# Token statistics sent as rows, and half of h built inside the FFN

## The edit

The statistics of all tokens (SR, 128 by 48) are transposed by TensorE in attention step 2, copied to 48 rows of SBUF by VectorE and sent to st_sc by one SyncE DMA. Of the eight units of h, four are built in the output projection; units 4 to 7 are cut in pieces and built in FFN steps 1 to 12, one in three steps, in buffers of their own, and written to h_sc from there. ScalarE's pieces of the four units that stay stand behind other tiles than before, and the first FFN weights are loaded after units 2 and 3. The normalization of token block 3 comes later in VectorE's order.

```diff
+RS_O = 18944
-XR_O = 16384
+XR_O = [16384, 15360]
+XH_O = 14336
+TH_O = 18432
+HSTEP = {1: 4, 4: 5, 7: 6, 10: 7}
...
+        def hx(n, o, w):
+            return rw(XD_O[n % 2] + o, w) if n < 4 else rx(ZA_O + o, w)
...
+                if u == 3:
+                    sync.wait_ge(rcp, 1)
+                    sync.dma_start(out=st_sc.rearrange("k (i r) -> (k i) r", r=P),
+                                   in_=RW[0:48, RS_O:RS_O + P]).then_inc(st2, 16)
...
-                        sync.wait_ge(st2, 48)
-                    else:
-                        sync.wait_ge(hmu, 4)
+                        sync.wait_ge(st2, 16)
...
-            for n in range(8):
-                if n + 1 < 8:
+            for j in range(2):
+                sync.wait_ge(pst[0][j], 16 * (NPAIR // 2))
+            for n in range(4):
+                if n + 1 < 4:
                     keep_2x(n + 1)
-                if n >= 4:
+                if n + 2 < 4:
+                    load_h(n + 2)
+                if n >= 2:
                     sync.wait_ge(hlo, n + 1)
-                    sync.dma_start(out=h_sc[n - 4], in_=XB[:, 7168 * (n % 2):7168 * (n % 2) + 7168]
-                                   ).then_inc(hos, 16)
-                if n + 2 < 8:
-                    load_h(n + 2)
-                if n >= 6:
-                    for j in range(2):
-                        sync.wait_ge(pst[0][j], 16 * (NPAIR // 2))
-                    load_w1(n - 6)
+                    sync.wait_ge(h2s, 16 * 4)
+                    load_w1(n - 2)
...
+                if g in HSTEP:
+                    if HSTEP[g] > 4:
+                        keep_h(HSTEP[g] - 1)
+                    load_h(HSTEP[g])
+                if g == 13:
+                    keep_h(7)
...
+                if g - 1 in HSTEP:
+                    keep_2x(HSTEP[g - 1])
...
-                if u == 3:
-                    gpsimd.wait_ge(rst, 4)
-                    with nc.allow_non_contiguous_dma(reason="token statistics to rows"):
-                        for k in range(3):
-                            gpsimd.dma_start(
-                                out=st_sc[k].rearrange("(i r) -> r i", r=P),
-                                in_=SR[:, 16 * k:16 * k + 16]).then_inc(st2, 16)
             p_lo(NU - 1)
             h_sub(0)
             h_sub(1)
-            for n in range(8):
+            for n in range(4):
                 h_lo(n)
-                if n + 2 < 8:
+                if n + 2 < 4:
                     h_sub(n + 2)
...
                 for q in range(1, 4):
                     y_lo(g, q)
+                if g in HSTEP:
+                    h_sub(HSTEP[g])
+                if g - 2 in HSTEP:
+                    h_lo(HSTEP[g - 2])
...
-                if u == 0:
-                    row_norm(3)
                 o_lo(u)
                 if u < 2:
                     x_lo(u + 2)
-            for n in range(8):
-                h_unit(n)
+                if u == 0:
+                    row_norm(3)
+                if u == 2:
+                    vector.wait_ge(rsd, 1)
+                    vector.tensor_copy(RW[0:48, RS_O:RS_O + P], bank(6, 0, P)[0:48, :]
+                                       ).then_inc(rcp, 1)
+            for n in range(4):
+                for j in range(2):
+                    h_2x(n, j)
+                vector.drain()
+                for j in range(2):
+                    h_mul(n, j)
+                h_affine(n)
+                h_xlo(n)
+                h_sums(n)
...
+                    if g - 1 in HSTEP:
+                        n = HSTEP[g - 1]
+                        if r in (1, 3):
+                            h_2x(n, r // 2)
+                        if r in (5, 7):
+                            vector.wait_ge(h2x, n + 1)
+                            h_mul(n, (r - 5) // 2)
+                        if r == 9:
+                            h_affine(n)
+                    if g - 2 in HSTEP:
+                        n = HSTEP[g - 2]
+                        if r == 3:
+                            h_xlo(n)
+                        if r == 7:
+                            h_sums(n)
...
-                if i in (6, 9, 12, 15, 18, 21, 24, 27):
-                    h_x(i // 3 - 2)
-                if i in (7, 10, 13, 16, 19, 22, 25, 28):
-                    h_t(i // 3 - 2)
+                if i in (7, 11, 17, 22):
+                    h_x((i - 6) // 5)
+                if i in (9, 13, 19, 24):
+                    h_t((i - 8) // 5)
...
-                scalar.wait_ge(hlo, 8)
+                scalar.wait_ge(hlo, 4)
...
+                if g - 1 in HSTEP:
+                    h_x(HSTEP[g - 1])
+                if g - 2 in HSTEP:
+                    h_t(HSTEP[g - 2])
...
+                if u == 3:
+                    tensor.wait_ge(rcp, 1)
...
+                if u == 2:
+                    tensor.wait_ge(rst, 4)
+                    tensor.transpose(bank(6, 0, P)[0:48, :], SR[:], ident[:]).then_inc(rsd, 1)
```

More of the change, by code:

```diff
@@ L259, in po, with h_op @@
             return HB[:, a:a + n]
+        def hx(n, o, w):
+            return rw(XD_O[n % 2] + o, w) if n < 4 else rx(ZA_O + o, w)
+        def h_op(n):
+            if n < 4:
+                a = HB[:, 7168 * n:7168 * n + 7168]
+                return a[:, 0:1536], a[:, 1536:3584], a[:, 3584:5120], a[:, 5120:7168]
+            return (HB[:, 2 * XH_O:2 * XH_O + 1536], WB[:, 2 * TH_O:2 * TH_O + 2048],
+                    HB[:, 2 * XH_O + 1536:2 * XH_O + 3072], XB[:, 2 * ZA_O:2 * ZA_O + 2048])
         def rt(b, tt):
@@ L294, in build_nc @@
         rst = sem("rst")
+        rsd = sem("rsd")
+        rcp = sem("rcp")
         st2 = sem("st2")
@@ L466, in load_h @@
                         sync.wait_ge(dd, NU)
-                        sync.wait_ge(st2, 48)
-                    else:
-                        sync.wait_ge(hmu, 4)
+                        sync.wait_ge(st2, 16)
                     for j in range(3):
                         sync.dma_start(
-                            out=rw(XR_O + 1024 * j, 1024),
+                            out=rw(XR_O[H] + 1024 * j, 1024),
                             in_=st_sc[j:j + 1, 1024 * H:1024 * H + 1024]
@@ L479, in load_h @@
                     sync.wait_ge(wlo, NCH)
-                else:
+                elif n < 4:
                     sync.wait_ge(hlo, n - 1)
-                d = XD_O[n % 2]
+                elif n > 4:
+                    sync.wait_ge(hos, 64 * (n - 4))
                 src = xt.rearrange("(j k r) t -> k r j t", j=2, k=4)[k]
                 t = 1024 * H
-                sync.dma_start(out=rw(d + 512, 1024).rearrange("r (j t) -> r j t", j=2),
+                sync.dma_start(out=hx(n, 512, 1024).rearrange("r (j t) -> r j t", j=2),
                                in_=src[:, :, t:t + 512]).then_inc(hxl[n % 2], 16)
-                sync.dma_start(out=rw(d, 3072).rearrange("r (j w) -> r j w", j=2)[:, :, 0:512],
-                               in_=src[:, :, t + 512:t + 1024]).then_inc(hxl[n % 2], 16)
+                sync.dma_start(
+                    out=hx(n, 0, 3072).rearrange("r (j w) -> r j w", j=2)[:, :, 0:512],
+                    in_=src[:, :, t + 512:t + 1024]).then_inc(hxl[n % 2], 16)
             def keep_2x(n):
@@ L492, in keep_2x, with keep_h @@
                 sync.wait_ge(h2x, n + 1)
-                sync.dma_start(out=r_sc[H, k], in_=rw(XD_O[n % 2] + 2048, 2048)
-                               ).then_inc(h2s, 16)
+                sync.dma_start(out=r_sc[H, k], in_=hx(n, 2048, 2048)).then_inc(h2s, 16)
+            def keep_h(n):
+                sync.wait_ge(hlo, n + 1)
+                o = 0
+                for a, w in zip(h_op(n), (1536, 2048, 1536, 2048)):
+                    sync.dma_start(out=h_sc[n - 4][:, o:o + w], in_=a).then_inc(hos, 16)
+                    o += w
             def load_w1(g):
@@ L529, in load_2x @@
                 nt, blk = z_tile(k)
+                if k == 0:
+                    sync.wait_ge(h2s, 16 * 4 * (H + 1))
                 if 16 * H + k >= 1:
@@ L559, in _ @@
                 sync.wait_ge(pst[1][j], 16 * (NPAIR // 2))
-            sync.wait_ge(h2s, 16 * 8)
             sync.wait_ge(wod, 32)
@@ L575, in _ @@
                 if g == NSUB - 1:
-                    sync.wait_ge(hos, 16 * 4)
+                    sync.wait_ge(hos, 64 * 4)
                     for m in range(7):
@@ L642, in h_sub @@
             def h_sub(n):
-                d = XD_O[n % 2]
                 gpsimd.wait_ge(hxl[n % 2], 32 * (n // 2 + 1))
                 gpsimd.wait_ge(hrl, 48 * (n // 4 + 1))
-                a = rw(d + 512, 1024).rearrange("r (j t) -> r j t", j=2)
-                b = rw(d, 3072).rearrange("r (j w) -> r j w", j=2)[:, :, 0:512]
+                a = hx(n, 512, 1024).rearrange("r (j t) -> r j t", j=2)
+                b = hx(n, 0, 3072).rearrange("r (j w) -> r j w", j=2)[:, :, 0:512]
                 for j, t in ((0, a), (1, b)):
-                    m = rw(XR_O + 512 * j, 512).unsqueeze(1).broadcast_to([P, 2, TB])
```

(59 more changed lines are left out.)

## What the kernel has to compute

```python
xn = layernorm(x)
q, k, v = xn @ Wq.T, xn @ Wk.T, xn @ Wv.T
s = (phi(q) . sum_t(phi(k) v^T)) / (phi(q) . sum_t(phi(k)) + 1e-6) @ Wo.T
h = layernorm(xn) * gamma + beta
w1, w2 = (fc1_q - 128) * fc1_scales, (fc2_q - 128) * fc2_scales
f = xn + 0.5 * (silu(h @ w1 + b1) @ w2 + b2)
out = x + s * silu(f)
```

## Where the time went without the edit

| what | before |
|---|---|
| time, median of 3 (lowest, highest) | 2547.13 us (2382.16, 2585.31) |
| the profiled execution's own time, its span | 2394.73 us, 2393.2 us |
| spans of the eight cores | 2353.9 to 2393.2 us |
| TensorE busy | 2181.3 us, 91% of the span |
| VectorE, GpSimd, ScalarE busy | 1083.6, 647.2, 524.9 us |
| TensorE's share of the chain that ended last | 76% |

### Its profile

One profiled execution on the slowest core, in us unless ns is written; L12 is line 12 of the kernel. 1 busy time (PEld: TensorE's weight loads), 2 busy tenths in 40 slices (PEclk: granted clock), 3 DMA queues, 4 the chain that ended last, 5 costly groups with the idle time before them and its releaser, 6 DMA issues.

```text
span 2393.2 us, 33298 instructions; the slowest of 8 cores (2353.9 to 2393.2 us)
## 1 busy us (share of the span) xinstructions
PE 2181.3 (91%) x11728; PEld 1158.7 (48%) x11728; DVE 1083.6 (45%) x1695; ACT 524.9 (22%) x762; POOL 647.2 (27%) x429
## 2 busy tenths in 40 slices
PE   3889399999999988863999999999999999999997
PEld 2556267667667653321444444444444444444443
DVE  6634233543543544664344444443434444444447
ACT  2232132333333421211211111111111111211112
POOL 1033244543553743342101110111112222221113
PEclk9889699999999999986999999999999999999999
DMA  6139986785886896647312231312532333422153
GB/s 179 36 97 146 124 218 145 195 208 147 208 210 165 200 261 179 149 131 201 130 73 97 76 111 62 110 54 97 154 115 83 133 126 130 146 92 106 49 163 115
DMA packets 98194, 324.33 MB, mean 136 GB/s; under 512 B 9456, under 2 KB 16880, under 8 KB 96496
## 3 DMA queue, kind: packets, MB, share of 16 engines
q1 hardware_dynamic: 93280, 313.78, 47.5%
q10 hardware_dynamic: 4608, 8.39, 1.0%
q0 software_dynamic: 144, 0.02, 0.0%
HBM read 236.15 MB, written 86.01 MB: 135 GB/s over the span
## 4 chain that ended last, share of the span: by engine, by line
PE 76%; DMA 8%; DVE 5%; DVEq 2%; another core or an unknown queue 2%; ACT 2%; issue 2%; POOL 2%; SPq 1%; POOLq 0%; ACTq 0%
PE PS L1243 23%; PE PS L1244 23%; PE PS L1245 23%; DMA RW<-xt 4%; PE PS L1341 2%; DMA w_sc<-RH 2%; PE PS L1348 1%; DVEq L882 1%; PE PS L1305 1%; PE PS L1325 1%; DMA RW<-w_sc 1%; DMA RW<-wv 1%; PE PS L1395 1%; PE PS L1313 1%
## 5 line engine op out<-in xcount | busy, mean ns | idle before, releaser
L1243 PE MATMUL PS<-RW,RX 128*128 128x512 bf16 (+1 forms) x1536 | 529.7, 345 | 2.2 <-ACT RH L1084 1.8
L1244 PE MATMUL PS<-RW,RX 128*128 128x512 bf16 (+1 forms) x1536 | 529.5, 345 | 0.0
L1245 PE MATMUL PS<-RW,RX 128*128 128x512 bf16 (+1 forms) x1536 | 529.3, 345 | 0.0
L967 DVE TENSOR_TENSOR RX<-PS,RX 128x512 f32<-128x512 f32 x360 | 248.8, 691 | 418.8 <-PE PS L1245 418.4
L690 POOL TENSOR_TENSOR RW<-RW 128x512 bf16<-128x512 f32 x128 | 151.8, 1188 | 915.9 <-ACT RW L1219 915.9
L1243 PE MATMUL PS<-RH,RW 128*128 128x512 bf16 x896 | 340.6, 380 | 25.6 <-DMA RW<-w_sc 25.6
L1243 PE MATMUL PS<-RX,RW 128*128 128x512 bf16 x768 | 300.6, 391 | 55.0 <-ACT RH L1112 50.0
L1244 PE MATMUL PS<-RH,RW 128*128 128x512 bf16 x896 | 340.6, 380 | 0.0
L1245 PE MATMUL PS<-RH,RW 128*128 128x512 bf16 x896 | 340.4, 380 | 0.0
L1213 ACT ACTIVATE RW<-RW,b1s 128x512 f32<-128x512 f32 x128 | 92.3, 721 | 958.2 <-DVE RW L987 958.2
L1244 PE MATMUL PS<-RX,RW 128*128 128x512 bf16 x768 | 300.2, 391 | 0.0
(11 more groups left out here) (111 smaller groups left out, 2128.8 us busy)
## 6 DMA issues: line engine op xcount, KB each, us to landing
RW<-w_sc SPq DMA_DIRECT2D x32, 1792.0 KB, 10.8
RX<-w_sc SPq DMA_DIRECT2D x32, 1024.0 KB, 6.6
RW<-fq SPq DMA_DIRECT2D x47, 512.0 KB, 11.1
RW<-fs SPq DMA_DIRECT2D x47, 512.0 KB, 13.4
w_sc<-RH SPq DMA_DIRECT2D x20, 896.0 KB, 7.7
w_sc<-RW SPq DMA_DIRECT2D x12, 896.0 KB, 5.9
w_sc<-RH SPq DMA_DIRECT2D x20, 512.0 KB, 6.7
RH<-fq SPq DMA_DIRECT2D x17, 512.0 KB, 8.2
```

Of the source, the lines that this page charges most:

```text
L967: vector.tensor_tensor(z, src, z, ALU.add).then_inc(zev, 1)
L1243: tensor.matmul(out, lh, rh_, start=start, stop=False)
L1244: tensor.matmul(out, lh, rl, start=False, stop=False)
L1245: return tensor.matmul(out, ll, rh_, start=False, stop=stop)
```

## A guess before measuring

The prediction took TensorE to set the end, with time to win only where it idles. From 2394.7 us it took 45 for the statistics and 60 for the projection, added 8 for stalls: about 2297 us, range 2262 to 2460.

## Timing with the edit

The kernel now needs 5.0% less time.

| what | before | after |
|---|---|---|
| time, median (lowest, highest) | 2464.64 us (2375.69, 2585.31), 4 runs | 2258.95 us (2254.56, 2387.05), 4 runs |
| the profiled execution's own time | 2394.73 us | 2260.34 us |
| ratio, 95% interval | | 0.9495 [0.9457, 0.9532] |
| TensorE busy, share of the span | 2181.3 us, 91% | 2153.2 us, 95% |
| first loads of the statistics' rows (h begins) | 904.8 us | 851.6 us |

The profiled executions differ by 134.4 us. The trace after lacks some matmuls (11532 stand beside 11729 weight loads), so its 2153.2 us of TensorE are a little low.

What follows compares the result with a forecast made beforehand.

Steps and rivals of the forecast that it cites:

- The two places of gain: Where TensorE idles: the stretch while the statistics are scattered, 45 us, and the output projection, about 60 us.
- The statistics: Attention steps: one DMA of rows replaces three GpSimd DMAs, saving a 43 us wait and 2 us for the clock.
- The projection: Output projection: of 75.6 us of TensorE waits for evictions and weights, 20 stay; 5 added for clock, about 60 gained.
- The 20 us: Output projection: the part of 75.6 us of waits left for the first units, whose loads and chain do not change.
- The clock: TensorE's granted clock: 2 us gained in the statistics' stretch and 5 us in the output projection.
- The moved units: FFN: four units use VectorE's free time but stand in the engines' instruction orders, adding 8 us of new stalls.
- The route that would have cost the gain: FFN: each of twelve steps with h work holds TensorE's banks for 9 us; all given back, about 2400 us.

## Afterwards

### Why the prediction was right in direction and its gain 38 us too small

Forecast were 2297 us, and 2258.95 were measured, 3 us below the range, which began at 2262. As a ratio to the kernel before, the forecast was 0.959 (2297 of 2394.7) and 0.9495 was measured. The two places of gain were named rightly; each was larger than the sum had it, and the term that was furthest off is the output projection's.

**The main cause** is that two things which kept TensorE idle were taken away: a jam of the DMA engines in the attention steps, worth 49 us, and a chain of eight serial units of h that outlasted the output projection, worth about 76 us. With the single-element DMAs alone put back the changed kernel took 2308 us instead of 2259; with all eight units alone put back it took 2329 and 2341 us. These two kernels, each with the other half of the change and the later normalization, took 0.9665 and 0.9777 of the time before. The product of the two ratios is 0.945, beside the 0.9495 [0.9457, 0.9532] of both halves together: the two gains about add up, and neither needs the other.

**The statistics: 45 us forecast, 53 measured, and one step misread.** The prediction saw ScalarE stand still between two activations with no engine as the cause and read it as ScalarE's own transfers, held up behind the four-byte writes. The hold-up is right, but ScalarE issues no transfers there. Its waits in the trace before, from 200 to 300 us, say what it stood for:

```profile
ACT RW L1043 <- DMA RW<-wq: 48.0, 1, 48.0
```

It waited for the next chunk of Wq, which it has to cast and which comes in its order ahead of the k rows. That load, issued by SyncE, took 62.2 us to land, beside 14.1 us in the changed kernel. The transfers of 200 to 290 us in the kernel before, in 40 slices (busy tenths of the DMA engines; GB/s):

```profile
DMA  0307997999996999999897699399696389998999
GB/s 11 117 7 315 274 169 153 160 211 157 22 11 8 11 13 11 10 9 13 8 10 9 11 20 27 15 86 33 20 93 16 18 260 246 202 223 268 206 235 184
```

From slice 11 on the engines are about as busy as before and move 8 to 27 GB/s for 36 us, 14 on average, and another 13 us pass before the rate is back. 6144 elements of four bytes, 24.6 KB in all, did this. It is the form of the transfer and not GpSimd's queue: with the same elements issued by SyncE the kernel took 2310 us. A reader of the profile learns that a stop "with no engine" in the chain is to be looked up in the waits of the engine that stopped, where the transfer is named. Here the misread step did no harm to the size: the wait for the k rows fell by 44.0 us, and 43 had been taken off. Of the 8 us that were missed, about 4 are TensorE's wait for the parts of x, which fell from 22.5 to 18.3 us. The normalization that moved later in VectorE's order is the likely cause: in every kernel that has it this wait is some 4 us shorter, and 3.9 of the 4.2 us lie before 150 us, while the single elements start at 213.9. No run undoes it alone. The rest are smaller waits and, by subtraction, the clock.

The Trainium skill, "DMA: Bandwidth & Descriptors", section "Specifications", asks for at least 512 B in a transfer for line rate; this case's trace is in line with it, with 14 GB/s from 222 to 258 us, while the four-byte elements are under way, and 201 GB/s from 250 to 300 us after the change. Its section "Queues, rings and completion order" says that each DMA engine takes turns between the queues that have work for it, a packet at a time; the late chunk of Wq, in another queue than the elements, is in line with that: from 222 to 258 us 132 packets of its queue and 87 of the elements' went through. No run here shows the turns themselves.

**The projection: 60 us forecast, 81 measured.** The prediction counted TensorE's waits, 50.0 us for evictions and 25.6 for the weights, kept 20 of them for the first units and added 5 for the clock. The step that failed is this remainder: the waits left were 5.9 us, not 20, so 69.7 us of waits went. The other 11.7 of the 81.4 us were no waits; they are put down to the clock below. The 20 us would have been about right had the change left ScalarE's pieces at their old tiles: with only that undone, the kernel took 2280 us, 21.5 more, and TensorE waited 17.2 us for evictions. The prediction had the new places in its diff and gave them nothing. Some 5 of the 81 us belong to the slowest core of the kernel before alone: on the middle one of the eight cores the stretch shrank by 76 us, about as much as putting all eight units back lost.

How the 75.6 us were split between two waits was also misleading. With eight units and ScalarE's pieces moved late, TensorE waited for no eviction, the first FFN weights were awaited for 78.9 us in one piece, and the time stayed (2342 us beside 2329 and 2341). What had to shrink was the chain of units, one load of x after the other at 26 to 28 us each, then 18 us for weights that go into the units' buffers. (The first of these weights went off behind the seventh unit, at 1112.3 us in the kernel before, and not behind the eighth, which ended at 1127.7, as the prediction had it.) Four units end before the projection does: in the changed kernel TensorE never waits for the first FFN weights. Whether another order of SyncE's loads and GpSimd's pieces, or weights in buffers of their own, would have made the chain of eight short enough was not tried.

**The clock: 7 us forecast, about 15 left by subtraction.** The 15 us are what the fall of TensorE's waits leaves of the gain: 3.7 of the 53.2 us and 11.7 of the 81.4. In the kernel before, TensorE's granted clock was 0.80 from 1000 to 1050 us with 30.80 us busy; in the changed one it was 1.00 through the projection from 900 us on. The whole stretch before, from 905 to 1130 us (PE, PEld, DVE, ACT, POOL busy, PEclk, DMA share, GB/s):

```profile
905.00:1130.00 225.00, 150.23 (x643) 64.80 (x640) 131.75 (x88) 40.37 (x43) 76.90 (x24) 0.84 0.58 157
```

Here 643 matmuls took 150.2 us. In the FFN, at a clock of 1.00, 465 took 100 us, and at that pace 643 would take 138.3: an estimate of 11.9 us for the lower clock, close to the 11.7. Behind its one wait of 5.0 us, near 892 us, the matmuls of the changed kernel start 0.43 us apart at first and then 0.22, as its chain of waits shows (start us, us, what):

```profile
894.74 0.43 PE PS L1302
895.17 0.43 PE PS L1303
895.60 0.29 PE PS L1304
896.10 0.22 PE PS L1303
```

These are the two levels, 1.2 and 2.4 GHz, and while TensorE stood wholly still for a 50 us stretch, in the kernel with eight units and ScalarE's pieces moved late, the granted clock there was 0.50. The Trainium skill, "TensorE: Matmul & The Clock Gate", section "What's actually happening", knows the same two levels; the trace agrees, with 0.43 and 0.22 us for the same matmul. The many short waits of the projection therefore cost more than their sum, and the prediction took too little for it.

**The moved units: 8 us of new stalls forecast, none measured.** From its first copy to its last the FFN took 1183.7 us before and after, and TensorE's waits for VectorE there are 0.4 us in both. From 1200 to 1300 us VectorE went from 42.10 to 52.31 us busy, ScalarE from 13.77 to 20.91 and GpSimd from 11.53 to 23.48. The pieces are short (a product of h takes 1.2 to 3.3 us there), and no bank that TensorE needed came free late behind them. The route that would have cost the gain, twelve steps with 9 us each, did not show at all.

Three differences make up the miss: 8 us more from the attention steps, 21 from the projection with its clock, and 8 us of stalls that never came are the 37 us by which the profiled times (2394.7 less 134.4 is 2260.3) lie under 2297.

### What to carry to other kernels

Before a wait is priced, ask which chain sets the end behind it: waits that lie in front of a longer chain go away for nothing, and come back as one long wait. Work that is serial, with one load in flight, belongs in the stage with the most slack, cut in pieces so short that the engine that must not stop never lacks a buffer meanwhile. And a few kilobytes sent element by element are not small: look at what every other transfer took to land while they were under way.

### What the runs showed of the hardware that was not expected

24.6 KB in four-byte elements held the DMA engines at 14 GB/s on average for 36 us when GpSimd issued them, and at 9 for 45 us when SyncE did. They stretched a 512 KB load in another queue from 14.1 to 62.2 us; turned into 48 rows, the same bytes landed in 3.9 us. Issued by SyncE, the three DMAs also held the issuing queue, 5.8 us at the median and 10.4 at most, against 0.377 us for the one DMA of rows.
